# Late tile list in eight steps, the last sequence's norm on ScalarE, all of the last combining on VectorE, and an opening chain at other tiles

## The chip, the cores and the metric

One NeuronCore of a Trainium2 chip runs the kernel. The metric is the device time of one execution in microseconds (us). The kernel before takes 862.96 us, the median of 3 runs (862.48 to 863.13). Engines are named as in the profile: PE is TensorE, DVE is VectorE, ACT is ScalarE, POOL is GpSimd, SP is SyncE, which here only issues DMAs.

## The reference

The input is 8 sequences of 512 tokens with 128 features. Three layers follow each other, each on the layer-normalized sum so far:

```python
x = x + 0.5 * ffn(layernorm(x))      # 8 experts, each token goes to the best 2
x = x + attention(layernorm(x))      # 16 heads of 8 features
x = x + 0.5 * ffn(layernorm(x))      # the same experts once more
# ffn: h = relu(x @ W1[e] + b1[e]); y = h @ W2[e] + b2[e]
#      weighted by a softmax over the token's two best router scores
```

All arithmetic of the experts is float32. Each token is in exactly two experts, so 8192 rows are computed in 64 full tiles of 128 rows, and up to 7 more because each of the 8 experts may end in a part-filled tile: NT is 71 tiles in either expert layer.

## The kernel before

The program is written by hand, engine by engine, with semaphores. Every engine has its own list of instructions in one order, and a wait in that list holds up all that stands behind it.

**Front.** The 32 token tiles are normalized in chunks of 8: DVE computes the moments (L1514, L1517, L1520), POOL the power -0.5 (L712), DVE the normalized tile `xn` (L1531). PE turns each group of 4 tiles (L1145), ACT copies it, PE multiplies it with the router weights (L1150) and turns the scores back (L1156). DVE then routes in two halves and builds a map from the slots of the 71 tiles to tokens.

**First expert loop.** Per tile n, POOL gathers 128 rows by an indirect DMA (L725, 8 buffers), PE turns them (`turn`, L1178), multiplies with W1 (`up`, L1187) and with W2 (`down`, L1198). ACT fetches the expert's weights (`fetch`) and does half of the hidden layer (L949), DVE copies the turned tile (`turned`), does the other half (`hidden`) and adds the bias (`result`, L1705). SP stores the result tile (L859, 4 buffers, so `result(n)` waits until tile n-4 is stored). PE's order within iteration n is: extra work, `turn(n+2)`, `up(n+1)`, `down(n)`. The work that opens attention for sequence 0 and 1 is put into iterations of this loop: from tile FIRST_TURN - 6 on, combining sequence 0, its moments, POOL's power (`deviation`, L579, behind the gather of tile 31), ACT's norm (L957), PE's turn and projections of q, k and v. SP stores q and k ahead of result tile 34 (`store_qk`, four DMAs of 512 KB) and, ahead of tile 36, brings them back in another layout (`expand_qk`, nine DMAs, L804 and L805). From tile FIRST_SCORE on PE computes one block of attention scores per tile (L1304) and DVE its maximum.

**Attention.** Eight sequences; beside them POOL normalizes and routes the finished sequences for the second expert layer and sends their rows to regions of `x_slots` by indirect DMAs (`send`, L658, 8 per sequence).

**Late expert loop.** The same per tile, with `turn2`, `up2`, `down2` on PE (L1207, L1216, L1229), `fetch2` and `hidden2` on ACT (L968, L977), `turned2`, `hidden2`, `result2` on DVE (L1721, L1730, L1735, L1738). SP loads tile n (L831) when result n-7 is there. POOL scatters every result by an indirect DMA (L769); `result2(n)` waits until the scatter of tile n-7 has landed (7 buffers). DVE's order in iteration n is: extra work, `turned2(n+2)`, `hidden2(n+1)`, `result2(n)`. The first 41 tiles hold full tiles of sequences 0 to 5. Which expert and rows the other 30 tiles take is found when the last sequence (7) is routed, in `tile_lists(1)` on DVE at tile 30. Before that, sequence 7 is normalized on POOL (`norm2`, iteration 10), and its 8 sends stand in POOL's iterations 29 to 32, two each; those of sequence 6 stand in iterations 2 to 5. SP's load of tile 41 waits for the list and for all sends. From tile 61 on the results of whole sequences are loaded back (`load_results`, L841) and combined into `x`: sequences 0 to 3 by DVE, 4 instructions per tile (L1745), sequence 4 by POOL in four wide instructions (L669, L673, L677), and 5 to 7 by DVE behind the loop.

Of the kernel before, what the change touches and what calls it, by code (L numbers as in the profile page):

```python
# [54 lines left out]
FIRST_TURN = 31  # L55
FIRST_SCORE = 38
# [31 lines left out]
BY_POOL = 4  # L88
BY_DVE = (0, 1, 2, 3)
LAST = (5, 6, 7)  # L90
FIRST_COMBINE = 61
# [6 lines left out]
def build(nc, x_in, wr_in, br_in, experts, wqkv_in, wo_in, bqk_in, bvo_in, out):  # L98
    with ExitStack() as ctx:  # L99
# [68 lines left out]
        with ExitStack() as ffn_only:  # L168
# [50 lines left out]
            scoreT = hT[0:E].rearrange("p b c n -> p b (c n)")  # L219
            ys = sb_ffn("ys", [P, AHEAD, D])  # L220
# [3 lines left out]
        pool_rows = xn[:].rearrange("p t d -> p (t d)")[:, (TT - TOPK * BT) * D:TT * D].rearrange("p (j t d) -> p j t d", j=TOPK, t=BT)  # L224
# [11 lines left out]
        rstd2 = sb("rstd2", [P, BT])  # L236
        xr = sb("xr", [P, TOPK, BT, ROW])
# [98 lines left out]
        xn_ready = sem("xn_ready")  # L336
        xnT_ps = sem("xnT_ps")
# [137 lines left out]
        def uses(k, deep=AHEAD):  # L475

            return (NT + deep - 1 - k) // deep

# [8 lines left out]
        def _(pool):  # L487
# [174 lines left out]
            def combine_last(b, m):  # L662

                seq = x[:, BT * b:BT * b + BT, :]
                if m < TOPK:
                    if m == 0:
                        pool.wait_ge(last_rows_in[b], 16)
                        pool.wait_ge(mixed2, 1)
                    nc.gpsimd.tensor_tensor(pool_rows[:, m], pool_rows[:, m], weight[:, m, BT * b:BT * b + BT].unsqueeze(2).to_broadcast([P, BT, D]),  # L669
                                            ALU.mult).then_inc(seq_weighted[m], 1)  # L670
                elif m == TOPK:
                    pool.wait_ge(seq_weighted[0], NB)
                    nc.gpsimd.tensor_tensor(seq, seq, pool_rows[:, 0], ALU.add).then_inc(seq_first, 1)  # L673
                else:
                    pool.wait_ge(seq_weighted[1], NB)
                    pool.wait_ge(seq_first, NB)
                    nc.gpsimd.tensor_tensor(seq, seq, pool_rows[:, 1], ALU.add).then_inc(seq_combined, 1)  # L677
# [44 lines left out]
            for t in range(NT):  # L722
# [25 lines left out]
                if t == 60:  # L748
                    norm(1)
# [3 lines left out]
            for m in range(NT):  # L753
# [20 lines left out]
        def _(sp):  # L774
# [39 lines left out]
            def load_tiles():  # L814

                for n in range(NT):
# [11 lines left out]
                    if FIRST_COMBINE + 2 <= n < FIRST_COMBINE + 2 + EARLY_BATCHES:  # L828
                        load_results((0, BY_POOL, 1, 2, 3, 5)[n - FIRST_COMBINE - 2])
# [8 lines left out]
            def load_results(b):  # L838

                room = pool_rows if b == BY_POOL else last_rows[:, b]  # L840
                sp.dma_start(room.rearrange("p j t d -> p j (t d)"), y_rows_v[b]).then_inc(last_rows_in[b % EARLY_BATCHES], 16)  # L841
# [52 lines left out]
            for q in range(TT // 4):  # L894
                sp.wait_ge(xn_ready, q + 1)
# [14 lines left out]
            for i, b in enumerate(BY_DVE):  # L910
                sp.wait_ge(combined, i + 1)
                store_out(b)
            sp.wait_ge(seq_combined, NB + 1)
            store_out(BY_POOL)
            scattered(NT)
            load_results(6)
            load_results(7)
            for i, b in enumerate(LAST):
                sp.wait_ge(combined, len(BY_DVE) + i + 1)
                store_out(b)  # L920
# [3 lines left out]
        def _(act):  # L924
            def front():
                for q in range(TT // 4 + 1):
                    if q < TT // 4:
# [25 lines left out]
            def norm_first():  # L953

                act.wait_ge(shifted_ready, 1)
# [134 lines left out]
            for n in range(NT):  # L1090
# [12 lines left out]
                elif n == FIRST_SCORE + 22:  # L1103
                    turn_x_out(1)
# [10 lines left out]
            for n in range(NT):  # L1115
# [4 lines left out]
                elif n == 19:  # L1120
                    nT_out(NB - 1)

                elif n == 28:
# [10 lines left out]
        def _(pe):  # L1134
# [4 lines left out]
            def front():  # L1139
                for q in range(TT // 4 + 2):  # L1140
                    if q < TT // 4:
                        pe.wait_ge(xn_ready, q + 1)
# [285 lines left out]
            for n in range(NT):  # L1428
# [15 lines left out]
                elif i == 22:  # L1444
# [11 lines left out]
                elif i == 22:  # L1456
                    pe.wait_ge(xbT_sb, 2)
# [11 lines left out]
            for n in range(NT):  # L1469
# [11 lines left out]
                elif n == 18:  # L1481
                    pe.wait_ge(o_sb, NB)
                    turn_n(NB - 1)
                elif n == 19:
                    route(NB - 1)
                elif n == 27:
# [9 lines left out]
        def _(dve):  # L1496
# [25 lines left out]
            def front():  # L1522

                for q in range(CHUNKS + 1):
# [3 lines left out]
                    if q:  # L1528
                        dve.wait_ge(rstd_ready, q)
                        for t in range(CT * (q - 1), CT * q):  # L1530
                            last = nc.vector.tensor_scalar(xn[:, t, :], x[:, t, :], meanvar[:, t, 0:1], rstd[:, t:t + 1],  # L1531
                                                           ALU.subtract, ALU.mult)
                            if t % 4 == 3:
                                last.then_inc(xn_ready, 1)
# [86 lines left out]
            def tile_lists(late):  # L1621

                dve.wait_ge(rank_sb, NB if late else EARLY_BATCHES)
                nc.vector.tensor_copy(counts_i[:, late, :], rank[:, BT, :]).then_inc(lists_sb, 1)
                dve.wait_ge(lists_sb, late + 1)
# [4 lines left out]
                if late:  # L1630
                    step(nc.vector.tensor_scalar(tiles_i2[:], counts_i[:], P - 1, None, ALU.add))
                    step(nc.vector.tensor_scalar(tiles_i2[:], tiles_i2[:], P.bit_length() - 1, None, ALU.logical_shift_right))
                    step(nc.vector.tensor_copy(tiles_f2[:], tiles_i2[:]))
                    nc.vector.tensor_tensor(starts[:, E:2 * E], starts[:, 0:E], lens[:, 0:E], ALU.add)
# [3 lines left out]
                else:  # L1638
                    step(nc.vector.tensor_scalar(full_i[:], counts_i[:, 0, :], P.bit_length() - 1, None, ALU.logical_shift_right))
                    step(nc.vector.tensor_copy(lens[:, 0:E], full_i[:]))  # L1640
                step(nc.vector.tensor_tensor_scan(ends2, ones_s[:, 0:segs], lens[:, 0:segs], 0.0, ALU.mult, ALU.add))
                step(nc.vector.tensor_tensor(jump[:, 0:segs], starts[:, 1:segs + 1], starts[:, 0:segs], ALU.subtract))
                step(nc.vector.tensor_tensor(jump[:, 0:segs], jump[:, 0:segs], lens[:, 0:segs], ALU.subtract))
                step(nc.vector.tensor_tensor(beyond[:, 0:hi - lo, 0:segs], tile_no[:, lo:hi].unsqueeze(2).to_broadcast(span),
                                             ends2.unsqueeze(1).to_broadcast(span), ALU.is_ge))
                step(nc.vector.tensor_reduce(seg[:, lo:hi], beyond[:, 0:hi - lo, 0:segs], AX.X, ALU.add))
# [362 lines left out]
```

## Time and profile before

| | |
|---|---|
| median of 3 runs | 862.96 us |
| the profiled execution, device time | 867.62 us |
| its span, first to last instruction | 865.9 us |
| busy: PE, DVE, ACT, POOL | 90%, 74%, 62%, 50% |
| granted TensorE clock, mean | 0.952 of full |
| front / first expert loop (about) | 0 to 76 us / 76 to 245 us |
| attention / late expert loop (about) | 245 to 680 us / 680 to 853 us |

The profile is of one execution, which took 4.66 us longer than the median run. Times in it are counted from the start of its span. A clock of 1.00 is 2.4 GHz, 0.50 is 1.2 GHz. In the trace the time of an instruction includes its latency, so that consecutive ones overlap a little: the distance of two starts is the cost of one in a row of them.

### The profile page before, as it was taken

Reading aid. Unit: us, or ns where it says so; the run is one execution under the profiler, and the core shown is the slowest. Engines: PE = TensorE matmul, PEld = TensorE weight load, DVE = VectorE, ACT = ScalarE, POOL = GpSimd, SP = SyncE. Lnnn points to the kernel's source line nnn. Section 1 sums busy time; section 2 is a strip of 40 time slices with the busy share of each in tenths; the row PEclk is TensorE's granted clock in tenths of the full one; section 3 lists DMA queues with packets and bytes.
Section 4 is the critical chain, followed back from the end, with each engine's and each line's share of the span. In section 5 each row is a group of like instructions: output and inputs, shape, how many; then the busy total and the mean of one; then the engine's idle time right before and its main releaser. Section 6 shows DMA issues by size and latency. Waiting matters only on the chain. (4 is left out here: it accounts for less than half of the span.)

```text
span 865.9 us, 19664 instructions
## 1 busy us (share of the span) xinstructions
PE 779.4 (90%) x5042; PEld 539.7 (62%) x5042; DVE 640.9 (74%) x1900; ACT 537.3 (62%) x1161; POOL 435.9 (50%) x581
## 2 busy tenths in 40 slices
PE   3545998799999999999999999999999899979992
PEld 1214998699964555555555555555555379979982
DVE  6794555378778889788888898888878446666686
ACT  1374776456556766675766666767666667647750
POOL 4086565854346343573664754441513337775453
PEclk9855999899999999999999999999999899989997
DMA  8983232821246363272452642624531312222264
GB/s 329 287 204 89 77 82 59 225 71 44 55 129 192 78 200 85 82 225 82 139 168 78 193 115 81 204 83 139 146 96 61 91 34 81 83 77 79 82 220 137
DMA packets 104859, 107.89 MB, mean 125 GB/s; under 512 B 9890, under 2 KB 85026, under 8 KB 102658
## 3 DMA queue, kind: packets, MB, share of 16 engines
q1 hardware_dynamic: 96130, 88.59, 34.8%
q0 software_dynamic: 8640, 18.24, 7.5%
q8 instruction: 42, 0.69, 0.3%
q14 instruction: 47, 0.39, 0.1%
HBM read 42.29 MB, written 53.94 MB: 111 GB/s over the span
## 5 line engine op out<-in xcount | busy, mean ns | idle before, releaser
L1820 DVE TENSOR_REDUCE neg_max<-psum 128x1 f32<-128x512 f32 x512 | 331.4, 684 | 55.9 <-PE psum L1304 55.0
L1027 ACT ACTIVATE xn<-psum 128x512 f32<-128x512 f32 x512 | 276.1, 596 | 121.7 <-PE psum L1313 119.0
L1313 PE MATMUL psum<-qx,kx 128*128 128x512 f32 x512 | 228.0, 450 | 1.4 <-ACT xn L1027 0.9
L1304 PE MATMUL psum<-kx,qx 128*128 128x512 f32 x512 | 207.5, 405 | 8.0 <-DMA qx<-qx 5.2
L1313 PEld LDWEIGHTS psum<-qx,kx 128*128 128x128 f32 x512 | 96.1, 189 | 132.5 <-ACT xn L1027 109.9
L1325 PE MATMUL psum<-xn,vx 128*32 128x512 f32 x1024 | 137.9, 611 | 0.7 <-ACT xn L1027 0.7
L1304 PEld LDWEIGHTS psum<-kx,qx 128*128 128x128 f32 x512 | 96.9, 189 | 31.4 <-DVE neg_max L1820 12.1
L769 POOL DMA_INDIRECT y_rows<-ys,row_to x71 | 69.9, 985 | 55.8 <-DVE ys L1738 45.2
L725 POOL DMA_INDIRECT xs<-xn_rows,token x71 | 67.7, 954 | 38.2 <-PE psum L1178 19.1
L1198 PE MATMUL psum<-w_all,hT 128*128 x568 | 79.8, 285 | 0.8 <-issue 0.7
L1187 PE MATMUL psum<-xsT,w_up 128*128 128x128 f32 x568 | 78.6, 283 | 0.0
L949 ACT ACTIVATE hT<-psum,w_up 128x128 f32<-128x128 f32 x142 | 44.4, 363 | 53.8 <-PE psum L1187 53.5
L1229 PE MATMUL psum<-w_all,hT 128*128 x568 | 76.2, 278 | 1.2 <-DVE hT L1730 1.2
L1216 PE MATMUL psum<-xsT,xn 128*128 128x128 f32 x568 | 76.7, 278 | 0.6 <-ACT xn L968 0.6
L977 ACT ACTIVATE hT<-psum,xn 128x128 f32<-128x128 f32 x142 | 44.5, 364 | 51.3 <-PE psum L1216 49.0
L1198 PEld LDWEIGHTS psum<-w_all,hT 128*128 128x128 f32 x568 | 72.3, 198 | 5.0 <-issue 2.9
L658 POOL DMA_INDIRECT x_slots<-xr,dest x64 | 62.2, 972 | 24.3 <-issue 21.5
L557 POOL DMA_INDIRECT rows<-y_slots,slot_now x64 | 61.3, 958 | 23.8 <-issue 17.0
L1187 PEld LDWEIGHTS psum<-xsT,w_up 128*128 128x128 f32 x568 | 72.2, 199 | 0.8 <-issue 0.6
L1697 DVE TENSOR_SCALAR hT<-psum,w_up 128x128 f32<-128x128 f32 x142 | 43.3, 346 | 37.6 <-PE psum L1187 37.5
L1216 PEld LDWEIGHTS psum<-xsT,xn 128*128 128x128 f32 x568 | 70.0, 194 | 1.5 <-DVE xsT L1721 0.8
L1229 PEld LDWEIGHTS psum<-w_all,hT 128*128 128x128 f32 x568 | 69.9, 194 | 1.5 <-issue 1.5
(236 smaller groups left out, 955.5 us busy)
## 6 DMA issues: line engine op xcount, KB each, us to landing
x_slots<-unfilled SPq DMA_DIRECT2D x32, 576.0 KB, 3.5
qk_rows<-q_parts SPq DMA_DIRECT2D x16, 512.0 KB
qk_rows<-k_parts SPq DMA_DIRECT2D x16, 512.0 KB, 4.0
qx<-qk_rows SPq DMA_DIRECT2D x32, 256.0 KB
kx<-qk_rows SPq DMA_DIRECT2D x32, 256.0 KB
rows<-x_slots SPq DMA_DIRECT2D x71, 72.0 KB
w_all<-in_experts SPq DMA_DIRECT2D x8, 578.0 KB, 11.5
y_slots<-ys SPq DMA_DIRECT2D x71, 64.0 KB
```

The lines of the kernel that those rows point to most:

```text
L658: nc.gpsimd.indirect_dma_start(x_slots, bass.IndirectOffsetOnAxis(ap=dest[:, j, t:t + 1], axis=0), xr[:, j, t, :], None).then_inc(sent, 16)
L725: nc.gpsimd.indirect_dma_start(xs[:, t % XS_DEEP, :], None, xn_rows, bass.IndirectOffsetOnAxis(ap=token[:, t:t + 1], axis=0)).then_inc(xs_ ...
L769: nc.gpsimd.indirect_dma_start(y_rows, bass.IndirectOffsetOnAxis(ap=row_to[:, m:m + 1], axis=0), ys2[:, m % DEEP, :], None).then_inc(y_out ...
L1027: nc.scalar.activation(probs[:, c % 2, j, :], ps_st[place], ACT.Exp, scale=HD ** -0.5).then_inc(exp_sb, 1)
L1187: mm = nc.tensor.matmul(ps_h[b][c], w_up[:, n % AHEAD, c * P:(c + 1) * P], xsT[:, b, :], start=True, stop=True)
L1198: mm = nc.tensor.matmul(ps_y[b], hT[:, b, c, :], w_all[:, one(e), W2_AT + c * D:W2_AT + (c + 1) * D].rearrange("p e n -> p (e n)"), start= ...
L1216: mm = nc.tensor.matmul(ps_h[b][c], w_up2[:, n % AHEAD, c * P:(c + 1) * P], xsT2[:, b, :], start=True, stop=True)
L1229: mm = nc.tensor.matmul(ps_y[b], hT2[:, b, c, :], w_all[:, one(e), W2_AT + c * D:W2_AT + (c + 1) * D].rearrange("p e n -> p (e n)"), start ...
L1304: nc.tensor.matmul(bank, qx[:, g, j, c * P:(c + 1) * P], kx[:, g, j, :], start=True, stop=True).then_inc(s_ps, 1)
L1313: nc.tensor.matmul(ps_st[place], kx[:, g, j, c * P:(c + 1) * P], qx[:, g, j, :], start=True, stop=True).then_inc(st_ps, 1)
L1325: mm = nc.tensor.matmul(ps_acc[32 * j:32 * j + 32, :], vx[:, c, J * g + j, :], probs[:, c % 2, j, :], start=(c == 0 and g % SHARE == 0), s ...
L1820: nc.vector.tensor_reduce(neg_max[:, g % 2, j, c:c + 1], bank, AX.X, ALU.max, negate=True).then_inc(s_max, 1)
```

## The change

Five things change together.

1. **Front.** ACT normalizes token tiles 0 to 15 (`activation` with scale `rstd` and bias `-mean*rstd`, which DVE computes per chunk); DVE normalizes tiles 16 to 31, behind all moments.
2. **Opening chain.** FIRST_TURN goes from 31 to 29 and FIRST_SCORE from 38 to 39. The gathers of sequence 0 stand in two iterations of POOL, four each, not in four of two; POOL's `deviation(0)` stands behind the gather of tile 33, not 31. SP stores q and k ahead of tile 31 and expands them ahead of tile 33. `turn_x(1)` moves from the 22nd to the 25th score, `norm(1)` from 60 to 62.
3. **Last sequence's norm.** POOL's `norm2` of sequence 7 (five wide or small instructions) becomes `deviation2` at iteration 9 (the power and a small copy); DVE computes the shift in its iteration 10, waiting for the power; ACT writes the eight normalized tiles in iterations 11 and 13. The rest of that sequence's routing moves four iterations earlier, and its sends stand one each in iterations 25 to 32.
4. **Late list.** `tile_lists(1)` is cut into eight steps, one in each of DVE's iterations 27 to 34.
5. **Combining.** DVE does all of it, three instructions per tile from tile 60 on; POOL's `combine_last` is gone, and SP waits for the last scatters and loads sequences 6 and 7 before it stores sequences 4 and 5.

```diff
-FIRST_TURN = 31
-FIRST_SCORE = 38
+FIRST_TURN = 29
+FIRST_SCORE = 39
+BY_ACT = 4
...
-BY_POOL = 4
-BY_DVE = (0, 1, 2, 3)
-LAST = (5, 6, 7)
-FIRST_COMBINE = 61
+FIRST_COMBINE = 60
+EACH = 3
+LATE_STEPS = 8
...
+            def deviation2(b):
+                pool.wait_ge(var2_ready, b + 1)
+                nc.gpsimd.tensor_tensor(rstd2[:], var_eps2[:], neg_half[:, 0:BT], ALU.pow).then_inc(rstd2_ready, 1)
+                pool.wait_ge(sent, 16 * TOPK * BT * b)
+                nc.gpsimd.tensor_copy(xr[:, :, :, D:D + 1].rearrange("p j t o -> p j (t o)"),
+                                      ids[:, :, BT * b:BT * b + BT]).then_inc(xr_ready, 1)
...
-                if 25 <= t < 29:
-                    gather(0, (2 * t - 50, 2 * t - 49), 8 + E - 1)
-                if t == 31:
+                if 25 <= t < 27:
+                    gather(0, range(4 * t - 100, 4 * t - 96), 8 + E - 1)
+                if t == 33:
                     deviation(0)
...
-                if t == 60:
+                if t == 62:
                     norm(1)
...
-                if m == 10:
-                    norm2(NB - 1)
+                if m == 9:
+                    deviation2(NB - 1)
+                if m == 20:
+                    choose(NB - 1)
                 if m == 24:
-                    choose(NB - 1)
-                if m == 28:
                     places(NB - 1)
-                if 29 <= m < 33:
-                    send(NB - 1, (2 * m - 58, 2 * m - 57))
-                if m in (62, 64, 66, 68):
-                    combine_last(BY_POOL, m // 2 - 31)
+                if m == 25:
+                    pool.wait_ge(xr_first, NB)
+                    pool.wait_ge(xr_ready, 2 * NB)
+                if 25 <= m < 33:
+                    send(NB - 1, (m - 25,))
...
-                    if t == 34:
+                    if t == 31:
                         store_qk(0, 0)
                         store_qk(0, 1)
-                    if t == 36:
+                    if t == 33:
                         for g in range(G - 1):
                             expand_qk(0, g)
...
+            def normalize_last(j):
+                if j == 0:
+                    act.wait_ge(shifted_ready, BY_ACT * 4 // CT + 2)
+                    act.wait_ge(sent, 16 * TOPK * BT * (NB - 1))
+                for t in range(BT):
+                    last = nc.scalar.activation(xr[:, j, t, 0:D], x[:, BT * (NB - 1) + t, :], ACT.Identity,
+                                                bias=shift2[:, t:t + 1], scale=rstd2[:, t:t + 1])
+                last.then_inc(xr_ready if j else xr_first, 1)
...
-                elif 20 <= n < 24:
-                    for m in range(3 * (n - 20), 3 * (n - 20) + 3):
+                elif n == 10:
+                    dve.wait_ge(rstd2_ready, NB)
+                    nc.vector.scalar_tensor_tensor(shift2[:], meanvar2[:, :, 0], -1.0, rstd2[:], ALU.mult, ALU.mult).then_inc(shifted_ready, 1)
+                elif 16 <= n < 20:
+                    for m in range(3 * (n - 16), 3 * (n - 16) + 3):
                         top2(NB - 1, m)
-                elif n == 30:
-                    tile_lists(1)
+                elif 27 <= n < 27 + LATE_STEPS:
+                    late_lists(n - 27)
...
-                if FIRST_COMBINE <= n < FIRST_COMBINE + TOPK * len(BY_DVE):
-                    combine_last(BY_DVE[(n - FIRST_COMBINE) // TOPK], (n - FIRST_COMBINE) % TOPK)
-            for b in LAST:
-                for j in range(TOPK):
-                    combine_last(b, j)
+                if n >= FIRST_COMBINE:
+                    for i in range(EACH):
+                        combine_last(EACH * (n - FIRST_COMBINE) + i)
+            for i in range(EACH * (NT - FIRST_COMBINE), TOPK * TT):
+                combine_last(i)
```

## Rows read from the trace of the kernel before

**Rows 1.** Chain that ended last, its end: start, length, what.

```profile
852.78 2.36 DMA y_rows<-ys,row_to
...
855.16 3.71 DMA qx<-y_rows
...
862.90 0.53 DVE x L1745 x2
```

**Rows 2.** Busy by stretch: PE, PEld, DVE, ACT, POOL; then clock, DMA share, GB/s.

```profile
761.00:773.00 12.00, 6.67 (x42) 6.46 (x41) 8.69 (x32) 3.44 (x7) 8.47 (x11) 0.72 0.20 60
...
828.00:853.00 25.00, 19.85 (x158) 18.19 (x156) 23.06 (x82) 11.04 (x26) 15.50 (x15) 1.00 0.48 167
```

**Rows 3.** Timeline of DVE: results of late tiles 8, 9, 60 and 70.

```profile
719.45 0.29 DVE L1738 TENSOR_TENSOR ys<-psum,xn 128x128 f32<-128x128 f32 x1 [0.21 <-PE psum L1229]
...
721.34 0.29 DVE L1738 TENSOR_TENSOR ys<-psum,xn 128x128 f32<-128x128 f32 x1 [0.22 <-PE psum L1229]
...
827.73 0.29 DVE L1738 TENSOR_TENSOR ys<-psum,xn 128x128 f32<-128x128 f32 x1 [0.22 <-PE psum L1229]
...
852.21 0.29 DVE L1738 TENSOR_TENSOR ys<-psum,xn 128x128 f32<-128x128 f32 x1 [1.07 <-PE psum L1229]
```

**Rows 4.** Timeline of PE in the opening chain, where it waits longest.

```profile
140.64 0.33 PE L1178 MATMUL psum<-ident,xs 128*128 128x128 f32 x1 [2.27 <-DMA xs<-xn_rows,token]
...
169.26 0.77 PE L1304 MATMUL psum<-kx,qx 128*128 128x512 f32 x1 [5.20 <-DMA qx<-qx]
```

**Rows 5.** Timeline of POOL and SP in the opening chain.

```profile
136.69 1.04 POOL L579 TENSOR_TENSOR rstd<-var_eps,neg_half 128x4 f32<-128x4 f32 x1 [6.64 <-DVE var_eps L1765]
...
155.17 2.15 SPq L795 DMA_DIRECT2D qk_rows<-k_parts  x2
...
163.52 0.33 SPq L804 DMA_DIRECT2D qx<-qk_rows  x1
```

**Rows 6.** Timeline of DVE: results of tiles 37 and 39, first loop.

```profile
163.10 0.29 DVE L1705 TENSOR_TENSOR ys<-psum,w_up 128x128 f32<-128x128 f32 x1 [0.36 <-PE psum L1198]
...
175.89 0.29 DVE L1705 TENSOR_TENSOR ys<-psum,w_up 128x128 f32<-128x128 f32 x1 [0.42 <-PE psum L1198]
```

**Rows 7.** Timeline of POOL, opening of the late loop.

```profile
709.64 1.02 POOL L658 DMA_INDIRECT x_slots<-xr,dest  x1 [0.92 <-POOL dest L651]
...
728.78 0.97 POOL L769 DMA_INDIRECT y_rows<-ys,row_to  x1 [0.30 <-issue]
729.78 1.05 POOL L607 TENSOR_TENSOR rstd<-var_eps,neg_half 128x4 f32<-128x4 f32 x1
```

**Rows 8.** Groups by line, ACT, 130 to 160 us: busy, mean ns, idle before.

```profile
L957 ACT ACTIVATE xb<-x,shifted_mean,rstd 128x128 f32<-128x128 f32 x4 | 1.6, 482 | 0.1
```

**Rows 9.** Timeline of PE, POOL and DVE around the late list.

```profile
761.12 1.06 PE L1216 MATMUL psum<-xsT,xn 128*128 128x128 f32 x8
...
764.12 1.01 POOL L658 DMA_INDIRECT x_slots<-xr,dest  x1 [0.30 <-issue]
764.32 0.90 DVE L1646 TENSOR_REDUCE seg<-beyond 128x30 f32<-128x720 f32 x1
...
768.40 0.45 PE L1207 MATMUL psum<-ident,rows 128*128 128x128 f32 x1 [5.33 <-DVE xsT L1721]
768.64 2.04 PE L1216 MATMUL psum<-xsT,xn 128*128 128x128 f32 x8
```

**Rows 10.** Timeline of POOL: the last of the 64 sends.

```profile
776.92 0.97 POOL L658 DMA_INDIRECT x_slots<-xr,dest  x1 [0.31 <-issue]
```

**Rows 11.** Waits of SP's queue: who, for whom, total, times, longest.

```profile
SPq L825 <- DMA x_slots<-xr,dest: 2.4, 1, 2.4
```

**Rows 12.** Timeline of DVE and POOL inside one tile of combining.

```profile
842.16 1.94 DVE L1735 TENSOR_TENSOR row_to<-rows,unused_no 128x1 int32<-128x1 f32 x1
842.80 1.27 POOL L673 TENSOR_TENSOR x<-x,xn 128x512 f32<-128x512 f32 x1
```

**Rows 13.** Timeline of PE in the front.

```profile
17.41 1.12 PE L1145 MATMUL psum<-ident,xn 128*128 128x128 f32 x4 [0.53 <-DVE xn L1531]
```

More of the change, by code:

```diff
@@ L909, in _ @@
             load_tiles()
[L910 to L919, printed above, removed]
+            for b in range(NB):
+                if b == EARLY_BATCHES - 2:
+                    scattered(NT)
+                    load_results(EARLY_BATCHES)
+                    load_results(EARLY_BATCHES + 1)
+                sp.wait_ge(combined, b + 1)
                 store_out(b)
@@ L925, in front, with normalize @@
             def front():
+                def normalize(q):
+                    act.wait_ge(shifted_ready, q * 4 // CT + 1)
+                    for t in range(4 * q, 4 * q + 4):
+                        last = nc.scalar.activation(xn[:, t, :], x[:, t, :], ACT.Identity, bias=shift[:, t:t + 1], scale=rstd[:, t:t + 1])
+                    last.then_inc(xn_ready, 1)
+                normalize(0)
                 for q in range(TT // 4 + 1):
+                    if q + 1 < BY_ACT:
+                        normalize(q + 1)
                     if q < TT // 4:
@@ L1527, in front @@
                         statistics(q)
-                    if q:
+                    if 1 <= q <= BY_ACT * 4 // CT:
                         dve.wait_ge(rstd_ready, q)
[L1530 to L1534, printed above, removed]
+                        part = slice(CT * (q - 1), CT * q)
+                        nc.vector.scalar_tensor_tensor(shift[:, part], meanvar[:, part, 0], -1.0, rstd[:, part],
+                                                       ALU.mult, ALU.mult).then_inc(shifted_ready, 1)
+                for q in range(BY_ACT * 4 // CT, CHUNKS):
+                    dve.wait_ge(rstd_ready, q + 1)
+                    for t in range(CT * q, CT * q + CT):
+                        last = nc.vector.tensor_scalar(xn[:, t, :], x[:, t, :], meanvar[:, t, 0:1], rstd[:, t:t + 1],
+                                                       ALU.subtract, ALU.mult)
+                        if t % 4 == 3:
+                            last.then_inc(xn_ready_dve, 1)
             def route():
@@ L1619, in mix2, with list_steps @@
                 dve.wait_ge(mixed2, 1)
[L1621 to L1625, printed above, removed]
+            def list_steps(late, parts):
                 segs = SEGS if late else E
@@ L1629, in tile_lists @@
                 ends2 = seg_ends[:, 0:segs]
-                if late:
+                if "jumps" in parts:
+                    step(nc.vector.tensor_tensor_scan(ends2, ones_s[:, 0:segs], lens[:, 0:segs], 0.0, ALU.mult, ALU.add))
+                    step(nc.vector.tensor_tensor(jump[:, 0:segs], starts[:, 1:segs + 1], starts[:, 0:segs], ALU.subtract))
+                    step(nc.vector.tensor_tensor(jump[:, 0:segs], jump[:, 0:segs], lens[:, 0:segs], ALU.subtract))
+                if "beyond" in parts:
+                    step(nc.vector.tensor_tensor(beyond[:, 0:hi - lo, 0:segs], tile_no[:, lo:hi].unsqueeze(2).to_broadcast(span),
+                                                 ends2.unsqueeze(1).to_broadcast(span), ALU.is_ge))
@@ new lines, in list_steps @@
+                if "seg" in parts:
+                    step(nc.vector.tensor_reduce(seg[:, lo:hi], beyond[:, 0:hi - lo, 0:segs], AX.X, ALU.add))
+                if "weigh" in parts:
+                    step(nc.vector.tensor_tensor(beyond[:, 0:hi - lo, 0:segs], beyond[:, 0:hi - lo, 0:segs],
+                                                 jump[:, 0:segs].unsqueeze(1).to_broadcast(span), ALU.mult))
+                if "sum" in parts:
+                    step(nc.vector.tensor_reduce(tile_f[:, lo:hi], beyond[:, 0:hi - lo, 0:segs], AX.X, ALU.add))
@@ new lines, in list_steps @@
+                if "rows" in parts:
+                    step(nc.vector.tensor_copy(seg_i[:, lo:hi], seg[:, lo:hi]))
+                    nc.vector.tensor_scalar(expert2[:, lo:hi], seg_i[:, lo:hi], E - 1, None, ALU.bitwise_and)
+                    step(nc.vector.tensor_tensor(tile_f[:, lo:hi], tile_f[:, lo:hi], tile_no[:, lo:hi], ALU.add))
+                    step(nc.vector.tensor_scalar(tile_f[:, lo:hi], tile_f[:, lo:hi], float(E * REGION // P), None, ALU.min))
+                    nc.vector.tensor_scalar(first_row[:, lo:hi], tile_f[:, lo:hi], float(P), None, ALU.mult).then_inc(lists, 1)
@@ new lines, in early_lists @@
+            def early_lists():
+                dve.wait_ge(rank_sb, EARLY_BATCHES)
+                nc.vector.tensor_copy(counts_i[:, 0, :], rank[:, BT, :]).then_inc(lists_sb, 1)
+                dve.wait_ge(lists_sb, 1)
+                step(nc.vector.tensor_scalar(full_i[:], counts_i[:, 0, :], P.bit_length() - 1, None, ALU.logical_shift_right))
+                step(nc.vector.tensor_copy(lens[:, 0:E], full_i[:]))
+                list_steps(0, ("jumps", "beyond", "seg", "weigh", "sum", "rows"))
```

100 lines of the change are left out of this document (44 added, 56 removed).

## The prediction

> **What bounds the kernel now.** I read the page first, then the chain that ended last, the table of stretches, the timelines of each engine in the two expert loops, and the waits. The chain [rows 1] covers only the end: last scatter, loads of two sequences, 16 combining steps, last store. It starts 13 us before the end and says nothing of the middle, so the argument goes by stretches. Two stretches of the late loop stand out [rows 2]: PE works 6.67 us in 12 around the late list, at a mean clock of 0.72, and 19.85 in 25 during the combining. Elsewhere a tile takes 1.90 us from result to result (719.45 to 721.34 [rows 3]), and PE is busy through it. So PE's own work is the bound, and what can be gained is where PE stands still. The first loop has two more, both in its opening chain [rows 4]. The edits aim at these four places; I price each, and then look for what they move.
>
> **Opening chain, first half.** PE waits 2.27 us for the gathered rows of tile 32 [rows 4]. Their gather is late because POOL stood 6.64 us in `deviation(0)`, waiting for DVE's variance [rows 5]. In the change the variance comes two tiles earlier (3.8 us, near 132.9), and POOL, after gathering tile 33, arrives at about 132.6, so it hardly waits. The gather it then holds up is tile 34's, needed some 10 us later. The eight gathers of sequence 0 end 2.5 us earlier on POOL and are wanted 3.8 us earlier by DVE, which had about 5 us from issue to use and keeps 3.6. The wait of 2.27 us goes, and with it the stretch of 1.2 GHz behind it, which I price like the one behind the list (2.0 us, below), a little less: -4.2 us.
>
> **Opening chain, second half.** From the result of tile 37 to that of 39 pass 12.79 us [rows 6]; by the period they should be 1.90 + 2.2, where 0.3 is for a score block. The rest, 8.7 us, is PE's 5.20 us wait for the expanded q and k [rows 4], the low clock behind it, and small waits. The path is: k ready, stores from 154.2, stored at about 163.5, first expansion [rows 5], scores 5.7 us later. In the change q and k are computed with tiles 30 and 31, at about 142 and 145.5 (first half gone, two tiles earlier), and SP sends q's megabyte at 142.5 and k's at 145.7, not both together; the expansion can start at about 150 and its first part is in at about 155.5. Scores begin with tile 39, at about 161. The wait is gone with 5 us to spare: -8.7 us. What is late next: the nine expansion DMAs now stand in SP's queue ahead of result tile 33, whose store lands about 9.9 us after their start (as that of tile 36 did before), at 159.6, while `result(37)` wants its buffer at 159.0: +0.3, bounded by 0 and +4 if the DMA engines are slower. The last score block now falls into the last tile, which had none: +0.6. Together -12.0 us (range -13 to -7).
>
> **Last sequence's norm.** This is the place that speaks against the change. In iteration 10 DVE waits for POOL's power, which stands ahead of POOL's scatter 9. DVE is there right after its result 9, at 721.6 [rows 3]. But POOL is far behind at that time: 8 sends of sequence 6 and the scatters 2 to 9 make 16 issues from 709.64 to 728.78, one per 1.27 us, against 1.90 us for the tile that brings three of them [rows 7]. The power of before, one scatter further on, began at 729.78 with no idle time ahead of it, so it is POOL's queue that sets its time, not the variance. In the change it starts when scatter 8 is issued, 728.78 - 1.27 + 0.97 = 728.5, and takes 1.05: DVE goes on at 729.65 and has stood 8.1 us. Behind its wait are `turned2(12)`, `hidden2(11)` and `result2(10)`, so PE has nothing after `down(10)`, from 723.3 to 730.0. DVE had about 0.7 us to spare in the tile, so the result comes 7.4 us late, and after such a pause PE runs at 1.2 GHz for a while; the pause at the list cost 2.0 us so, this one may cost 0.9 to 2.2, I take 1.7. Sum +9.1 us. POOL catches up meanwhile; that its wide norm is gone gives back 0.2, since PE's turn and routing fill the time around it. ACT's eight activations take 1.65 us per four [rows 8] against 0.5 us of idle time per tile; ACT finishes `hidden2` just before PE asks: +0.3 (0 to 1.5).
>
> **Late list.** Before, all of it ran in one go; PE stood 5.33 us and then did its eight `up` matmuls in 2.04 us instead of 1.06, `down` alike [rows 9]: 5.33 + 2.0 = 7.3 us. The eight steps take 0.85, 0.44, 0.67, 0.94, 0.94, 0.93, 0.94 and 0.84 us, 6.55 together, and DVE has 0.74 idle in each tile; its lag grows to 0.9 us in the last steps, where PE can bear about 1.2 for lag and step together. Cost left +0.4 (0 to 2): -6.9 us. Through the wide steps POOL's issues keep their usual length, 1.01 us beside a step of 0.90 [rows 9]. The Trainium skill, SBUF — State Buffer, section Who interferes with whom, says that a two-input VectorE operation on SBUF and a GpSimd operation that reads SBUF exclude each other for a whole instruction; by it the sends, now beside all eight steps, could each be held up; by the rows they are not.
>
> **Sends and tile 41.** The sends now come one per tile, so POOL issues 2 x 1.27 = 2.54 us of work per 1.90 us tile, from the routing places in iteration 24 on. Counting from result 23: places done and scatter 24 at +4.7, then 15 issues to the last send at +23.9. Landing takes about 4.0 us (last send at 776.92 [rows 10], SP released near 780.9 after a wait of 2.4 [rows 11]). So SP loads tile 41 at +28.0, in at +29.9, and PE turns it after result 38, at +28.4. Before, the list's pause gave POOL this time. Cost +1.6 us (0 to 3).
>
> **Combining.** Ten tiles take 852.21 - 827.73 = 24.5 us [rows 3]; ten at 1.90, the last two 0.8 shorter for lack of a turn and an `up`, would be 18.2. The excess has two parts: each of POOL's four wide instructions stops DVE, as the small L1735 that took 1.94 and ended with POOL's 1.27 [rows 12]; and four combining steps at 0.27 make DVE's tile 2.03. In the change no wide POOL work is left, and three steps make DVE's tile 1.78, below PE's 1.90: -6.2 us (-4 to -6.5). Eight more steps of sequence 4 fall to DVE, most behind the loop, as cover: 18 steps of 0.27 = 4.9 us after the last result, while the loads of sequences 6 and 7 land 6.4 us after it (855.16 + 3.71 - 852.5 [rows 1]). Without that cover they would cost 1.9. One store more just ahead of the loads: +0.3. Together -5.9 us.
>
> **Front.** PE works at the low clock here and waits only 0.53 us for DVE [rows 13]. ACT, with 0.41 us per tile and its copies, delivers the first groups 0.4 us later than DVE did; DVE's earlier end meets no wait, since its routing waits for PE. +0.4 us (-0.5 to +1.5).
>
> **Sum.** 0.4 - 12.0 + 9.1 - 0.2 + 0.3 - 6.9 + 1.6 - 5.9 = -13.6. Against the profiled execution, 867.6 - 13.6 = 854.0; that one is 4.66 above the median of the runs, so for the median 862.96 - 13.6 = 849.4 us.
>
> **Rivals.**
> - *DVE does not stand at iteration 10.* Then the 9.1 us are not lost: 840.3 us. For it: only if POOL's sends were issued faster than 1.27. Against it: [rows 7] show the queue without a gap, and nothing ahead of it is changed. Chance 0.12.
> - *The opening chain gives half.* The stall moves to the store of tile 33 (a landing 5 us later than I count), with a pause and a low clock of its own: +6, 855.4 us. For it: DMA share 1.0 in such stretches; against it: q's and k's stores are now apart. Chance 0.14.
> - *POOL's issues wait for DVE's wide steps.* Four steps of 0.9 fall beside the sends: up to 3.6 us later at tile 41, 853.0 us. The rule of the Trainium skill named above (SBUF — State Buffer, Who interferes with whom) would bring this about. [rows 9] speak against it. Chance 0.06.
> - *Slower.* The wait at iteration 10 decides alone if the power comes 13.6 us later than I count, at 743, which takes 11 further issues ahead of it; then 863 or more. Nothing on POOL's list gives that many. Chance 0.04.
> - The sum as worked out has 0.6, and 0.04 stays for others.
>
> The range goes from the first rival (840) to just over the second: 839.5 to 857, which leaves out about 0.15. A difference under 0.2% (1.7 us) is about what a measurement cannot tell from none. Faster 0.94, within it 0.02, slower 0.04.
>
> **What would show it.** In the profile after: no wait of PE for gathers or for expanded q and k in the first loop; in the late loop a wait of DVE of about 8 us ahead of the shift, released by POOL's power, with PE idle near 7 us and its clock down behind; no pause at tiles 27 to 34; SP's wait for sends over 5 us and a short PE wait at tile 41; ten combining tiles in about 18.5 us. Wrong I would be most if POOL were on time at iteration 9, or if the expansions' DMAs held up the result stores.

## The result and the profile after

| | median of the runs | lowest to highest | profiled execution | its span | clock |
|---|---|---|---|---|---|
| before | 862.72 us (4 runs) | 861.96 to 863.13 | 867.62 us | 865.9 us | 0.952 |
| after | 852.95 us (4 runs) | 851.27 to 855.42 | 854.19 us | 852.5 us | 0.957 |

The ratio is 0.989, 95% interval 0.9861 to 0.9919: 9.8 us less where 13.6 were forecast (849.4 us). Five further runs of the same kernel on another occasion had a median of 852.58 us beside 863.27 before, a ratio of 0.9878 (0.9862 to 0.9894).

The two profiled spans differ by 13.4 us, more than the medians. The table cuts this difference at results of DVE. Its attention row is no effect of the change: from the last result of the first loop to the first of the second pass 457.59 us in the trace of before, 454.34 in that of after, and 452.51 in the next execution of the very same kernel. Without that row the traces give -10.2 us, close to what the medians give.

| stretch | before, us | after, us | difference | forecast |
|---|---|---|---|---|
| start to result 0, first loop | 83.27 | 83.14 | -0.1 | +0.4 |
| result 0 to 36, opening chain's first half | 77.85 | 73.99 | -3.9 | -4.2 |
| result 36 to 70, its second half | 83.51 | 80.45 | -3.1 | -7.8 |
| attention | 457.59 | 454.34 | -3.3 | 0 |
| late result 0 to 29, last norm | 58.99 | 68.56 | +9.6 | +9.2 |
| late result 29 to 37, list | 22.70 | 15.55 | -7.2 | -6.9 |
| late result 37 to 60, tile 41 | 43.82 | 44.14 | +0.3 | +1.6 |
| late result 60 to the end | 38.17 | 32.33 | -5.8 | -5.9 |

One row is far off: the second half of the opening chain. Here are the four stretches of the aimed-at places, after: the opening chain, the late loop around iteration 10, the list (to be read beside the first of [rows 2]) and the combining (beside the second).

```profile
150.00:170.00 20.00, 16.61 (x129) 16.23 (x130) 8.88 (x32) 10.34 (x25) 16.67 (x19) 0.91 0.69 160
...
711.00:723.00 12.00, 5.08 (x31) 4.85 (x30) 2.21 (x11) 4.27 (x11) 8.75 (x10) 0.79 0.23 69
...
753.00:765.00 12.00, 12.00 (x108) 11.94 (x108) 10.39 (x45) 8.51 (x19) 8.84 (x9) 1.00 0.33 92
...
814.00:839.00 25.00, 24.47 (x216) 24.03 (x214) 22.02 (x95) 15.87 (x36) 13.45 (x14) 1.00 0.65 214
```

PE now works through the list without a gap (12.00 of 12, clock 1.00, where it worked 6.67 at 0.72) and through the combining (24.47 of 25). It stands in the two others, the opening chain and late iteration 10.

**Opening chain.** POOL's power now begins at 132.83 with no idle time ahead of it, against 6.64 us in [rows 5], and PE nowhere waits for the gathered rows:

```profile
132.83 1.04 POOL L588 TENSOR_TENSOR rstd<-var_eps,neg_half 128x4 f32<-128x4 f32 x1
```

What stands in place of the two waits of [rows 4] is in DVE's and PE's timelines and in SP's queue. First DVE's results 36, 37, 38 and 39:

```profile
157.13 0.29 DVE L1748 TENSOR_TENSOR ys<-psum,w_up 128x128 f32<-128x128 f32 x1 [0.28 <-PE psum L1218]
163.38 0.29 DVE L1748 TENSOR_TENSOR ys<-psum,w_up 128x128 f32<-128x128 f32 x1 [4.64 <-DMA y_slots<-ys]
164.31 0.28 DVE L1748 TENSOR_TENSOR ys<-psum,w_up 128x128 f32<-128x128 f32 x1
...
167.76 0.29 DVE L1748 TENSOR_TENSOR ys<-psum,w_up 128x128 f32<-128x128 f32 x1 [0.93 <-PE psum L1218]
```

PE's first instruction behind that wait:

```profile
164.02 0.30 PE L1198 MATMUL psum<-ident,xs 128*128 128x128 f32 x1 [3.13 <-DVE xsT L1731]
```

The wait ends when the store of tile 33 has landed; it stands in the chain that ended last, from its issue to its landing:

```profile
155.99 7.30 DMA y_slots<-ys
```

And SP's queue, where L806 and L807 are the nine expansions and L860 is the store of result tiles, tile 33 first:

```profile
142.68 0.89 SPq L797 DMA_DIRECT2D qk_rows<-q_parts  x2
145.58 0.91 SPq L797 DMA_DIRECT2D qk_rows<-k_parts  x2
...
150.80 0.33 SPq L806 DMA_DIRECT2D qx<-qk_rows  x1
...
155.36 0.59 SPq L807 DMA_DIRECT2D qx<-qx  x1
155.99 8.94 SPq L860 DMA_DIRECT2D y_slots<-ys  x6
```

q and k are sent at 142.7 and 145.6 and the expansion starts at 150.8 (forecast 142.5, 145.7, 150). But `result(37)` waits 4.64 us for its buffer, that is for the store of tile 33, which was issued at 155.99 and landed at 163.3: 12.5 us after the first expansion began, where the forecast had 9.9. PE stands 3.13 us, and the results 39 and 40 take 3.45 and 2.53 us instead of 2.13 each.

**Late iteration 10.** POOL's queue, DVE's shift and PE (three timelines, one fence each):

```profile
717.08 0.96 POOL L771 DMA_INDIRECT y_rows<-ys,row_to  x1 [0.30 <-issue]
718.06 1.06 POOL L674 TENSOR_TENSOR rstd<-var_eps,neg_half 128x4 f32<-128x4 f32 x1
```

```profile
710.89 0.29 DVE L1781 TENSOR_TENSOR ys<-psum,xn 128x128 f32<-128x128 f32 x1 [0.22 <-PE psum L1249]
...
719.15 0.16 DVE L2008 SCALAR_TENSOR_TENSOR shift<-meanvar,rstd 128x4 f32<-128x4 f32 x1 [7.97 <-POOL rstd L674]
...
720.02 0.28 DVE L1781 TENSOR_TENSOR ys<-psum,xn 128x128 f32<-128x128 f32 x1
```

```profile
719.67 0.45 PE L1227 MATMUL psum<-ident,rows 128*128 128x128 f32 x1 [6.92 <-DVE xsT L1764]
719.92 2.05 PE L1236 MATMUL psum<-xsT,xn 128*128 128x128 f32 x8
```

The power starts 7.17 us after result 9 (forecast 7.16, from [rows 3] and [rows 7]), DVE stands 7.97 us (8.1), PE 6.92 (6.7). The intervals of results 10, 11 and 12 are 9.13, 3.69 and 2.50 us, 9.6 us more than three tiles of 1.90: 7.2 for the wait, 2.4 for PE at the low clock behind it, where 1.7 was taken (0.9 to 2.2).

**List, sends, tile 41.** Each of the four wide steps still takes DVE 0.9 us, only now it lies in a tile of its own. Two of them, one of either kind (groups by line, DVE, 753 to 770 us: busy and mean ns, then idle time before):

```profile
L1657 DVE TENSOR_TENSOR beyond<-tile_no,seg_ends 128x720 f32<-128x720 f32 x1 | 0.9, 898 | 0.0
L1660 DVE TENSOR_REDUCE seg<-beyond 128x30 f32<-128x720 f32 x1 | 0.9, 890 | 0.0
```

The last send and what follows it, in the chain that ended last, which now reaches back beyond the combining:

```profile
773.00 2.29 DMA x_slots<-xr,dest
776.07 1.91 DMA rows<-x_slots
778.36 1.01 PE psum L1236 x8
```

SP waited 5.6 us for the sends (2.4 in [rows 11]):

```profile
SPq L827 <- DMA x_slots<-xr,dest: 5.6, 1, 5.6
```

The last send starts 24.0 us after result 23 (749.02; forecast 23.9), but SP goes on 3.07 us after it, not 4.0. Tile 41 is in at 777.98; only 0.3 us are lost here, where 1.6 were forecast.

**End.** Ten combining tiles take 838.57 - 820.17 = 18.4 us (24.5 before). Behind the last result the chain runs as in [rows 1] over the last scatter and the loads to DVE's last combining steps, and takes 13.9 us against 13.7:

```profile
839.19 2.61 DMA y_rows<-ys,row_to
841.82 3.62 DMA qx<-y_rows
```

### The profile page after: what moved, and what is told of

The parts are those of the page before. It is cut to its first block, busy times and chain, and to the rows that moved or that the text cites. A ratio compares the mean times of both kernels' runs of the same rounds, so it can differ in the third digit from the quotient of the medians.

```text
span 852.5 us, 19674 instructions
## 1 busy us (share of the span) xinstructions
PE 772.5 (91%) x5042; PEld 537.1 (63%) x5042; DVE 633.4 (74%) x1895; ACT 545.4 (64%) x1185; POOL 428.4 (50%) x574
## 4 chain that ended last, share of the span: by engine, by line
PE 79%; DVE 8%; issue 3%; DMA 3%; ACT 3%; POOL 2%; SPq 1%; DVEq 0%; POOLq 0%; ACTq 0%
PE psum L1333 15%; PE psum L1345 14%; PE psum L1324 13%; PE psum L1207 7%; PE psum L1236 7%; PE psum L1218 7%; PE psum L1249 6%; PE psum L1281 2%; DVE neg_max L1865 1%; POOL y_rows L771 1%; ACT tile_row L1096 1%; PE psum L1198 1%; ACT tile_row L1094 1%; PE psum L1170 1%; DMA y_slots<-ys 1%
## 5 line engine op out<-in xcount | busy, mean ns | idle before, releaser
L1236 PE MATMUL psum<-xsT,xn 128*128 128x128 f32 x568 | 78.5, 283 | 0.6 <-ACT xn L975 0.6
L1236 PEld LDWEIGHTS psum<-xsT,xn 128*128 128x128 f32 x568 | 72.0, 199 | 1.1 <-DVE xsT L1764 0.8
```

Source lines behind the costliest of these rows:

```text
L1236: mm = nc.tensor.matmul(ps_h[b][c], w_up2[:, n % AHEAD, c * P:(c + 1) * P], xsT2[:, b, :], start=True, stop=True)
```

## The experiments

Every median is of the device time; the ratio is to the kernel before, on the same chip. The first four share one set of runs of before (863.27 us), the last four another on another chip (862.91 us).

**The changed kernel again.**

> The changed kernel once more. If the 3.3 us by which attention was shorter in its profile than in that of the kernel before are chance from one execution to the next, this profile shows attention (last result of the first loop to first result of the late loop) anywhere between 454 and 458 us, while the stretches of the two expert loops repeat to 0.3 us, and the median is 9 to 11 us below the kernel before. If the change made attention shorter, it repeats at 454.3.

852.58 us (851.83 to 854.29), ratio 0.9878 (0.9862 to 0.9894). This is what the next three are compared with. Attention took 452.51 us, so the 3.3 us are no property of the change; the expectation still missed twice, since 452.51 lies below its 454 to 458 us, and the stretches of the expert loops repeated to 0.5 us (the start to result 0 to 0.9 us), not to 0.3.

**POOL's power ahead of the sends.** Is the 9.1 us price at iteration 10 that of POOL's queue?

```
                 nc.gpsimd.tensor_tensor(rstd2[:], var_eps2[:], neg_half[:, 0:BT], ALU.pow).then_inc(rstd2_ready, 1)
+
+            def ids2(b):
+
                 pool.wait_ge(sent, 16 * TOPK * BT * b)
...
+                if m == 5:
+                    deviation2(NB - 1)
                 if 2 <= m < 6:
                     send(NB - 2, (2 * m - 4, 2 * m - 3))
                 if m == 9:
-                    deviation2(NB - 1)
+                    ids2(NB - 1)
...
-                elif n == 11:
-                    normalize_last(0)
                 elif n == 13:
+                    normalize_last(0)
+                elif n == 16:
                     normalize_last(1)
```

> The changed kernel with POOL's power ahead of its iteration 5 instead of 9, and ACT's two halves of the norm in iterations 13 and 16. Theory: DVE's stand of 8.0 us at iteration 10 is POOL's queue alone; now the power is issued at about 0.5 us before DVE asks, the wait is under 1 us, no pause of PE, no low clock, and the late loop is 8.5 to 9.6 us shorter: about 843.5 us. Rival: the pause only let POOL catch up; without it POOL is behind when results 15 to 18 want their scattered buffers and when tile 41 wants its rows, so half comes back as other waits: 847 to 849 us.

843.37 us (842.10 to 844.68), ratio 0.9766 (0.9749 to 0.9782): 9.2 us below the kernel after. POOL's queue and DVE:

```profile
708.05 0.97 POOL L776 DMA_INDIRECT y_rows<-ys,row_to  x1 [0.31 <-DVE ys L1786]
709.05 1.05 POOL L674 TENSOR_TENSOR rstd<-var_eps,neg_half 128x4 f32<-128x4 f32 x1
710.30 1.03 POOL L667 DMA_INDIRECT x_slots<-xr,dest  x1 [0.20 <-issue]
```

```profile
710.13 0.17 DVE L2013 SCALAR_TENSOR_TENSOR shift<-meanvar,rstd 128x4 f32<-128x4 f32 x1 [0.31 <-POOL rstd L674]
```

The same power of 1.05 us, two sends and four scatters earlier, meets a DVE that waits 0.31 us. The two sends behind it come 1.3 us later, and nothing asks for them. Of the rival's other waits one shows: result 13 waits 0.72 us for its scattered buffer. ACT's two halves of the norm stand later too, but the wait that went was DVE's for POOL's power.

**The expansions in threes.** Is the wait at result 37 that of a store behind nine expansions in SP's queue?

```
-                    if t == 33:
-                        for g in range(G - 1):
-                            expand_qk(0, g)
+                    if t in (33, 36, 39):
+                        expand_qk(0, (t - 33) // 3)
```

> The changed kernel with SP's nine expansion DMAs in three groups of three, ahead of result tiles 33, 36 and 39, not all ahead of 33. Theory: the wait of result 37 for the store of tile 33 (4.64 us, then low clock) comes from the queue order alone, so it goes: 4.5 to 5 us faster than the changed kernel, about 848 us. Rival: the DMA engines are full in any order, so the wait only moves to results 40 to 43 or to the first scores: under 1.5 us gained.

847.75 us (846.61 to 848.44), ratio 0.9819 (0.9805 to 0.9833): 4.8 us below the kernel after. SP's queue and DVE's results 36, 37, 38:

```profile
150.23 0.33 SPq L806 DMA_DIRECT2D qx<-qk_rows  x1
...
152.20 3.34 SPq L859 DMA_DIRECT2D y_slots<-ys  x3
155.75 0.33 SPq L806 DMA_DIRECT2D qx<-qk_rows  x1
...
157.23 4.00 SPq L859 DMA_DIRECT2D y_slots<-ys  x3
161.41 0.32 SPq L806 DMA_DIRECT2D qx<-qk_rows  x1
```

```profile
156.80 0.29 DVE L1747 TENSOR_TENSOR ys<-psum,w_up 128x128 f32<-128x128 f32 x1 [0.28 <-PE psum L1217]
158.69 0.29 DVE L1747 TENSOR_TENSOR ys<-psum,w_up 128x128 f32<-128x128 f32 x1 [0.28 <-PE psum L1217]
160.59 0.29 DVE L1747 TENSOR_TENSOR ys<-psum,w_up 128x128 f32<-128x128 f32 x1 [0.28 <-PE psum L1217]
```

The store of tile 33 goes out at 152.20 instead of 155.99, and the wait is gone. The last three expansions go out 7 us later than the last three did, and PE does not miss them. The stretch to hold against the first row of the result section's fence:

```profile
150.00:170.00 20.00, 20.00 (x173) 19.60 (x174) 12.71 (x43) 13.20 (x29) 16.18 (x19) 1.00 0.64 158
```

PE works 20.00 of 20 us where it worked 16.61, with almost the same traffic (158 GB/s and a DMA share of 0.64, against 160 and 0.69). The DMA engines were not too slow for the work; it stood in the wrong order.

**Both.** The two edits together.

> Both edits. If the two waits are independent the gains add: about 14 us below the changed kernel, 838 to 840 us. If they share something (POOL's backlog, the clock), clearly less than the sum of the two single runs.

839.06 us (838.54 to 839.56), ratio 0.9716 (0.9702 to 0.9730): 13.5 us below the kernel after, 24.2 below before, and the fastest of all. The two gains add up to 14.0, so the two places hardly touch each other. PE is busy in both (views by stretch), and what the chain shows next in the late loop is tile 41 again, its load issued 3.06 us after the last send:

```profile
150.00:170.00 20.00, 20.00 (x173) 19.64 (x174) 12.70 (x43) 13.20 (x29) 16.23 (x19) 1.00 0.68 157
703.00:715.00 12.00, 12.00 (x110) 12.00 (x109) 7.44 (x33) 9.57 (x24) 9.78 (x11) 1.00 0.30 91
```

```profile
758.31 2.29 DMA x_slots<-xr,dest
761.37 1.90 DMA rows<-x_slots
```

**The opening chain alone, on the kernel before.** The edits are those of the change to `FIRST_TURN`, `FIRST_SCORE`, the gathers, `deviation(0)`, `norm(1)`, `turn_x(1)` and the places of `store_qk` and `expand_qk`.

> The kernel before with the opening chain's edits alone (turn of sequence 0 at tile 29, scores from tile 39, gathers in fours, the variance's power at tile 33, q and k stored ahead of tile 31 and expanded ahead of tile 33). Theory after the first four runs: first half -4.0, second half -8.7 + 5.0 for the late store of tile 33 = -3.7, together -7.7 us: 855.3 against 863.0, with result 37 about 6.2 us after result 36. Rival, the prediction's own number: -12.0 us, 851.0.

857.01 us (855.89 to 857.74), ratio 0.9927 (0.9913 to 0.9940), -5.9 us by the medians, -6.3 by the ratio. DVE's wait, with L1705 the result:

```profile
DVE ys L1705 <- DMA y_slots<-ys: 5.0, 1, 5.0
```

Result 37 comes 6.61 us after result 36, and at result 70 the trace is 6.4 us ahead of that of before once the front's difference of 0.2 is taken off. The prediction's -12.0 is excluded. The -7.7 expected here was still 1.3 too much by the traces (1.8 by the medians): it left out the score block in the last tile (0.7), and the wait came out 0.4 longer; the rest is less than executions differ by.

**The list in steps alone, on the kernel before.** Routing, places and sends of the last sequence stay where they were; the steps are those of the change, at iterations 30 to 37, and ACT's exponential moves from 36 to 39.

```
-                elif n == 30:
-                    tile_lists(1)
+                elif 30 <= n < 30 + LATE_STEPS:
+                    late_lists(n - 30)
-                elif n == 35:
+                elif n == 38:
                     dve.wait_ge(chosen_ready, (BT + 1) * NB)
                     nc.vector.tensor_tensor(gap2[:], top[:, 1, :], top[:, 0, :], ALU.subtract).then_inc(gap2_ready, 1)
-                elif n == 38:
+                elif n == 41:
                     mix2()
```

> The kernel before with the late list in eight steps (iterations 30 to 37) and the list's two followers moved to 38 to 41; routing, places and sends of the last sequence stay where they were, three tiles later than in the change. Theory: PE's wait of 5.33 us and its slow stretch of 2.0 go (-7.3), +0.4 for the steps; but the last list step now ends with iteration 37 and POOL's sends no longer have a pause to catch up in, so SP loads tile 41 later than in the change: a wait of about 4 us at tile 41 comes in its place, net -3, 860. Rival: the chain to tile 41 has that much to spare, net -6.9, 856.

860.59 us (859.52 to 863.06), ratio 0.9974 (0.9965 to 0.9982), -2.3 us. The pause at the list is gone (results 29 to 37 in 15.54 us instead of 22.70), and a pause at tile 41 has taken its place: SP waits 8.9 us for the sends, PE 3.31 for the rows, and the results 38 to 42 take 5.4 us more than before. Waits of SP's queue, then PE's timeline, where L1208 turns tile 41:

```profile
SPq L826 <- DMA x_slots<-xr,dest: 8.9, 1, 8.9
```

```profile
775.96 0.33 PE L1208 MATMUL psum<-ident,rows 128*128 128x128 f32 x1 [3.31 <-DMA rows<-x_slots]
```

**The combining alone, on the kernel before.** The edits are those of the change to `combine_last`, `load_results` and SP's end.

> The kernel before with the combining part alone (three steps of DVE per tile from tile 60, none on POOL). Theory: -6.0 us, 857.0, tiles 60 to 70 in about 18.5 us instead of 24.5. Rival: the loads of sequences 6 and 7 then end the kernel, and of the gain in the loop 2 us are lost behind it: -4, 859.

857.12 us (855.98 to 859.26), ratio 0.9933 (0.9919 to 0.9947), -5.8 us; tiles 60 to 70 take 18.4 us. Behind the loop, DVE's timeline:

```profile
840.50 0.29 DVE L1712 TENSOR_TENSOR ys<-psum,xn 128x128 f32<-128x128 f32 x1
840.71 5.05 DVE L1720 SCALAR_TENSOR_TENSOR x<-qx,weight,x 128x128 f32<-128x128 f32 x18
847.26 4.54 DVE L1720 SCALAR_TENSOR_TENSOR x<-qx,weight,x 128x128 f32<-128x128 f32 x16 [1.50 <-DMA qx<-y_rows]
```

The 18 steps of the other sequences take 5.05 us, and DVE then still waits 1.50 for the loads: they are covered.

**The front back on DVE, on the kernel after.** DVE normalises all 32 tiles chunk by chunk, and ACT's `normalize` is left out.

```
-BY_ACT = 4
+BY_ACT = 0
```

> The changed kernel with the first normalisation back on DVE in the order of the kernel before (ACT normalises none of the 16 first tiles). The prediction gave this part +0.4, so undoing it would give 852.2 against 852.6; the two traces showed -0.1, so undoing it would give 852.7. Rival: ACT's share is worth more than 1 us because DVE is freed for the routing: 853.6 or more.

853.95 us (851.18 to 854.90), ratio 0.9896 (0.9880 to 0.9911). The interval overlaps that of the kernel after (0.9862 to 0.9894), so neither +0.4, nor 0, nor a gain of 1 us from ACT's share is excluded. All ten traces together say a little more: result 0 comes at 81.72 to 83.27 us in the five with the old front (mean 82.5) and at 82.20 to 83.14 in the five with the new one (mean 82.7). So the front is worth little, and whether it gains or loses stays open, within about 1 us.

## Why the prediction came out as it did

The time, 852.95 us, lies in the range (839.5 to 857.0) and on the side given 0.94, and the sum was 3.8 us too hopeful. One of the places priced, the second half of the opening chain, left its bounds, by a misread landing; in the traces it missed by 4.7 us, and tile 41, which missed by 1.3 us in the other direction, hides part of that. That the profiled execution took 854.19 us where the prediction had 854.0 for it is luck: the rows other than attention missed by +3.4 us together, and attention was 3.3 us shorter for no reason in the change. By its own steps:

- **Opening chain, first half: right in mechanism, its size good to about 1 us.** -3.9 us measured by result 36 against -4.2. But results 0 to 36 took 76.63 and 77.96 us in two other kernels with the old opening (the list alone, the combining alone) beside 77.85, and 73.9 to 74.3 in all seven with the new one, so the gain is 2.3 to 4.0 us. The first of the two had the same wait of PE and no low clock behind it. PE's timeline, before and then the list alone:

```profile
140.85 1.88 PE L1187 MATMUL psum<-xsT,w_up 128*128 128x128 f32 x8
```

```profile
139.77 0.33 PE L1179 MATMUL psum<-ident,xs 128*128 128x128 f32 x1 [2.31 <-DMA xs<-xn_rows,token]
139.97 1.13 PE L1188 MATMUL psum<-xsT,w_up 128*128 128x128 f32 x8
```

- **Opening chain, second half: the mis-sized term.** The step reads: the nine expansion DMAs "now stand in SP's queue ahead of result tile 33, whose store lands about 9.9 us after their start", hence "+0.3, bounded by 0 and +4". The place, the buffer and the instruction that waits were named; what was wrong is the landing, 12.5 us after the start. What that cost is best measured by putting the store ahead of six of the nine: results 36 to 40 take 16.90 us before, 13.16 after and 8.13 with the expansions in threes. So the edit is worth -8.8 without the wait (forecast -8.7, right), and the wait takes back 5.0 of it, outside the bound of +4. The store was forecast for 159.6 and landed at 163.3: 1.1 us because the expansions began at 150.8 and not at 149.7, and 2.6 because 9.9 us was a misreading. No row shows it, and the trace of before has another value: a store has landed when the last of its completion events is in, and those of tile 36 come from 174.02 to 175.53 us, which is 12.0 us after the first expansion at 163.52. In the two other kernels with this order, the list alone and the combining alone, it is 12.4 and 12.1. So the landing was hardly longer in its new place (12.1 to 13.1 us in five executions); it had cost nothing in the old one, since `result(40)` came at 178.02 and did not wait for it. With 12.0 the step would have had the landing at 161.7, 2.7 us after `result(37)` asks, and slow tiles behind the wait. All five executions with the nine in a row on this path show the wait, with 4.3 to 5.0 us of DVE and 12.7 to 13.5 for results 36 to 40. In that of after DVE's 4.64 us became 3.13 at PE and 1.7 in results 39 and 40. This was the second rival, "the opening chain gives half", given 0.14 at +6 on top of the sum; measured are 4.7 on top of it.
- **Last tile's score block: right.** The interval of result 70 went from 1.30 to 2.01 us: +0.7 against +0.6.
- **Iteration 10: right in its place and, in sum, its size.** 7.97 us of DVE's wait against 8.1, and +9.6 in all against +9.1. The low clock behind it cost 2.4 us, just outside the 0.9 to 2.2 given for it; over the four executions with this stand, late results 0 to 29 take 8.9 to 10.1 us more than before. The rival without a stand (0.12) is excluded, and moving the one power gives the 9.2 us back.
- **List: right, with a condition that the prediction had as a separate term.** -7.2 us against -6.9. The list alone gives -2.3, since its pause had covered the sends: its last send starts 27.1 us after result 23, as in the kernel before, and 24.0 after it in the kernel after, whose routing, places and first sends stand four tiles earlier. These are the other part of the edit; no run has them alone. The forecast had put that cover into words ("before, the list's pause gave POOL this time"), but at +1.6, and it became +0.3: SP went on 3.07 us after the start of the last send, not 4.0.
- **POOL's issues beside DVE's wide steps: right.** The rival in which they wait for each other (0.06) would have put the last send up to 3.6 us later; it starts 24.0 us after result 23, where a plain row of issues at 1.27 gives 23.9. Wide arithmetic on POOL did stop DVE before: the small L1735 of [rows 12] took 1.94 us beside it and takes 0.15 now (L1778). Of the ten tiles of before, the four with a wide POOL instruction took 3.71, 2.68, 3.94 and 2.90 us, where those between them took about 2.03; that is 5.1 of the 6.1 us that the ten tiles gained, and the rest goes by the fourth combining step that each tile no longer has. The Trainium skill, SBUF — State Buffer, section Who interferes with whom, states that a two-input VectorE operation on SBUF and a GpSimd operation that reads SBUF exclude each other; on POOL's arithmetic these rows agree. On its sends they show no such delay beside four steps of 0.90 us, two `tensor_tensor` and two `tensor_reduce`; the same section says that neither of these was seen to stall a DMA that GpSimd issues, so the prediction's rival had read its rule too widely.
- **Combining: right.** -5.9 us in the traces against -5.9, and -5.8 when done alone.
- **Front: open.** +0.4 was forecast, -0.1 read from the pair of traces, and both are smaller than what executions of one kernel differ by.

Of the profiled difference 3.3 us are attention's own variation, and the number to hold against the medians, 849.4, does not contain it. The parts add up: opening -5.9 and combining -5.8, each measured alone, and the list with the early sends about -6.9, read from the two traces (-7.2 and +0.3), make -18.6; the stand at iteration 10 takes 9.2 back, measured by undoing it; -9.4 remains, beside -9.8 and -10.7 measured.

## What to carry to other kernels

When transfers are moved forward in an in-order queue, compute for every store that is now behind them when its buffer is asked for next, and take the landing from the completion events of such a store, also where nothing waited for it; if the slack is near zero, price the wait and the slow tiles after it, or send the large transfers in pieces between the small ones. A one-microsecond instruction that another engine waits for belongs ahead of the queue's backlog, not at the place where its result is nominally due: here that one move was worth as much as the whole change. A pause that is removed may have been another engine's time to catch up, so try the removal alone before it is credited.

## What the runs showed of the hardware

- The landing of a 64 KB store depends on what the same queue had sent ahead of it. By its completion events it landed 1.5 us after its issue with nothing near it (tiles 28 and 32 of before), about 4.6 us behind three expansions, and 6.1 to 7.6 us behind nine (eight executions). The traffic of the stretch was the same with three and with nine (158 and 160 GB/s).
- Attention took 452.4 to 454.5 us in nine profiled executions and 457.6 in the tenth, that of before. The kernels with only the list or only the combining changed, where attention is as before, had 454.1 and 453.1, and the fastest kernel 454.5.
- A wait of PE of 2.3 us for gathered rows was followed by a low clock in two executions and by none in a third.
- Behind the same stand of PE at late iteration 10 (result 10 after 9.0 to 9.1 us) the results 11 and 12 took 3.69 and 2.50 us in one execution, 3.69 and 2.92 in another of the same kernel, and 3.48 and 1.90 with the expansions in threes: 1.6 to 2.8 us of slow matmuls. A price of this kind taken from one trace is good to about 1 us.
